# Quantised GELU of a fused attention and feed-forward kernel: grid index taken from PSUM on ScalarE, remainder from PSUM on VectorE

## What was changed

The normalised input is scaled by 256 when it is made, so that the hidden tile comes out of TensorE already multiplied; the projections take the factor out again in the scale of their activation. ScalarE makes `ix` directly from PSUM as bf16, whose eight bits of mantissa at an offset of 12288 round the value to a multiple of 64, the grid. VectorE makes the remainder `hm` directly from PSUM, and rounds it as it writes an integer; `hq` is gone, and with it one of four VectorE instructions of a step. The hidden bank is free for TensorE after `hm`, which waits for `ix` of the same step. The order of VectorE's step becomes slope, `hm`, `yq`. The loads of `w2` are the same in both kernels.

```diff
-                a.activation(xsd..., AF.Sqrt, bias=cep[0:np_, :], scale=1.0)
+                a.activation(xsd..., AF.Sqrt, bias=cex[0:np_, :], scale=1.0 / 65536.0)
...
-        hq = [at("hq%d" % i, FB + 7168 * i, [128, 512], I32) for i in range(3)]
-        hm = [at("hm%d" % i, FB + 7168 * i, [128, 512], F32) for i in range(3)]
+        hm = [at("hm%d" % i, FB + 7168 * i, [128, 512], I32) for i in range(3)]
-        ix = [at("ix%d" % i, FB + 7168 * i + 6144, [128, 512], I16) for i in range(3)]
+        ix = [at("ix%d" % i, FB + 7168 * i + 6144, [128, 512], BF16) for i in range(3)]
...
@@ tensor
                             if g >= 2:
-                                pe.wait_ge(f_hq, g - 1)
+                                pe.wait_ge(f_hm, g - 1)
...
@@ vector
                 def slope(g):
                     v.wait_ge(f_dg, g + 1)
-                    vraw.join(v)
+                    v.wait_ge(f_hm, g + 1)
...
-                    if g < NG:
-                        v.wait_ge(f_w1mm, g + 1)
-                        if g >= 3:
-                            v.wait_ge(f_act, g - 2)
-                        v.tensor_scalar(hq[g % 3][:], ps1(g), 256.0, b1s[:, i:i + 1], ALU.mult, ALU.add
-                                        ).then_inc(f_hq, 1)
                     if 2 <= g < NG + 2:
                         slope(g - 2)
-                    if 1 <= g < NG + 1:
-                        v.wait_ge(f_ix, g)
-                        v.wait_ge(f_hq, g)
-                        vraw.step(v.scalar_tensor_tensor(hm[(g - 1) % 3][:], ix[(g - 1) % 3][:], -64.0,
-                                                         hq[(g - 1) % 3][:], ALU.mult, ALU.add))
+                    if g < NG:
+                        v.wait_ge(f_ix, g + 1)
+                        vraw.join(v)
+                        v.scalar_tensor_tensor(hm[g % 3][:], ps1(g), b1s[:, i:i + 1], ix[g % 3][:],
+                                               ALU.add, ALU.subtract).then_inc(f_hm, 1)
@@ scalar
                     if g < NG:
-                        a.wait_ge(f_hq, g + 1)
+                        a.wait_ge(f_w1mm, g + 1)
                         if g >= 3:
                             a.wait_ge(f_yq, g - 2)
-                        a.activation(ix[g % 3][:], hq[g % 3][:], AF.Copy, bias=-63.0 / 128.0, scale=1.0 / 64.0
+                        a.activation(ix[g % 3][:], ps1(g), AF.Identity, bias=b1i[:, g % FC:g % FC + 1], scale=1.0
                                      ).then_inc(f_ix, 1)
...
-                        a.activation(glo[g % 3][:], ix[g % 3][:], AF.Gelu, scale=0.25)
+                        a.activation(glo[g % 3][:], ix[g % 3][:], AF.Gelu, bias=cg0[:], scale=1.0 / 256.0)
-                        a.activation(ghi[g % 3][:], ix[g % 3][:], AF.Gelu, bias=c25[:], scale=0.25).then_inc(f_act, 1)
+                        a.activation(ghi[g % 3][:], ix[g % 3][:], AF.Gelu, bias=cg1[:], scale=1.0 / 256.0).then_inc(f_act, 1)
```

More of the change, by code:

```diff
@@ L107, in build_nc @@
         cR = at("cR", CONST + 2304, [128, WK], BF16)
-        c25 = at("c25", CONST + 2400, [128, 1], F32)
+        cg0 = at("cg0", CONST + 2400, [128, 1], F32)
+        cg1 = at("cg1", CONST + 2560, [128, 1], F32)
         b1s = at("b1s", CONST + 2432, [128, FC], F32)
@@ L168, in build_nc @@
         f_w1mm = sem("f_w1mm")
-        f_hq = sem("f_hq")
+        f_hm = sem("f_hm")
+        f_b1 = sem("f_b1")
         f_ix = sem("f_ix")
@@ L222, in build_nc @@
         kbs = at("kbs", SM + 3392, [128, 1], F32)
+        cex = at("cex", SM + 3424, [128, 1], F32)
         wtmp = sq[1]
@@ L318, in _ @@
                              in_=Wwin.rearrange("(kc p) j -> p kc j", p=128)).then_inc(s_wwin, 16)
-                gp.memset(c25[:], 0.25)
+                gp.memset(cg0[:], -48.0)
+                gp.memset(cg1[:], -47.75)
+                gp.memset(cex[:], 1e-5 / 65536.0)
                 gp.memset(cep[:], 1e-5).then_inc(s_set, 1)
@@ L400, in _ @@
                 v.tensor_scalar(qbs[:], qbs[:], 0.125, None, ALU.mult)
-                v.tensor_scalar(b1s[:], b1s[:], 256.0, None, ALU.mult).then_inc(s_set, 1)
+                v.tensor_scalar(b1s[:], b1s[:], 256.0, 12288.0, ALU.mult, ALU.add).then_inc(s_set, 1)
                 for i in range(NU + 2):
@@ L413, in _ @@
                 v.wait_ge(w_mm, 1)
-                v.tensor_tensor(wtmp[:, 0:512].rearrange("p (t w) -> p t w", w=2 * H),
-                                PB[:, 0:512].rearrange("p (t w) -> p t w", w=2 * H),
-                                bwb[:].unsqueeze(1).broadcast_to([128, NT, 2 * H]), ALU.add).then_inc(w_in, 1)
+                v.scalar_tensor_tensor(wtmp[:, 0:512].rearrange("p (t w) -> p t w", w=2 * H),
+                                       PB[:, 0:512].rearrange("p (t w) -> p t w", w=2 * H), 1.0 / 256.0,
+                                       bwb[:].unsqueeze(1).broadcast_to([128, NT, 2 * H]), ALU.mult, ALU.add
+                                       ).then_inc(w_in, 1)
                 th = wtmp[:, 512:1024].rearrange("p (t w c a) -> p w t c a", t=NT, w=2, a=2)
@@ L437, in x_dev @@
                         a.wait_ge(x_n, t - 1)
-                    a.activation(xsd[t % 2][0:np_, :], xst[t % 2][0:np_, 13:14], AF.Sqrt, bias=cep[0:np_, :],
-                                 scale=1.0).then_inc(x_sd, 1)
+                    a.activation(xsd[t % 2][0:np_, :], xst[t % 2][0:np_, 13:14], AF.Sqrt, bias=cex[0:np_, :],
+                                 scale=1.0 / 65536.0).then_inc(x_sd, 1)
                 def x_out(t):
@@ L487, in _ @@
                                 a.wait_ge(p_n, l - 3)
-                            a.activation(sv[l % 4][0:np_, :], slot(i)[0:np_, :], AF.Silu).then_inc(p_silu, 1)
+                            a.activation(sv[l % 4][0:np_, :], slot(i)[0:np_, :], AF.Silu, scale=1.0 / 256.0).then_inc(p_silu, 1)
                             if l >= 2:
@@ L497, in _ @@
                                          slot(i)[0:np_, :].rearrange("p (c a d) -> p c a d", a=2, d=D),
-                                         AF.Silu).then_inc(p_silu, 1)
+                                         AF.Silu, scale=1.0 / 256.0).then_inc(p_silu, 1)
                     if i == NU:
@@ L747, in build_nc @@
         yq = [at("yq%d" % i, FB + 7168 * i + 4096, [128, 512], I32) for i in range(3)]
-        ix = [at("ix%d" % i, FB + 7168 * i + 6144, [128, 512], I16) for i in range(3)]
+        ix = [at("ix%d" % i, FB + 7168 * i + 6144, [128, 512], BF16) for i in range(3)]
+        b1i = at("b1i", CONST, [128, FC], F32)
         w2big = at("w2big", W1A, [128, 28 * 1024], BF16)
@@ L932, in whole @@
                                            ).then_inc(f_yq, 1)
+                v.tensor_scalar(b1i[:], b1s[:], -32.0, None, ALU.add).then_inc(f_b1, 1)
                 def out_sum(e):
@@ L990, in _ @@
             def _(a):
+                a.wait_ge(f_b1, 1)
                 for st in range(NG + 3):
```

## What the kernel has to compute

```python
def _L0_ffn_ref(x, w1, b1, w2, b2):          # x here is the layer-normalised input xn
    def float2fix(x, mantissa_bits):         # round to multiples of 2^-8
        s = 2.0 ** mantissa_bits
        return jnp.round(x * s) / s
    def pwlin_gelu_basic(x, mi, mo):
        xq = float2fix(x, mi)
        y = jnp.interp(xq, _PWL_X, _PWL_Y)   # 33 breakpoints on [-4, 4], 0.25 apart, of the exact GELU
        y = jnp.where(xq > 4.0, xq, jnp.where(xq < -4.0, 0.0, y))
        return float2fix(y, mo)
    h = float2fix(jnp.einsum('bsd,df->bsf', x, w1) + b1, 8)
    h = float2fix(pwlin_gelu_basic(h, 8, 8), 8)
    return float2fix(jnp.einsum('bsf,fd->bsd', h, w2) + b2, 8)

xn = _layernorm(x)
# _L0_attn_ref: q, k, v = silu projections of xn, layer norms of q and k per head,
# a soft window of 17 neighbours, then silu(out @ Wout)
x = x + _L0_attn_ref(xn, ...) + _L0_ffn_ref(xn, w1, b1, w2, b2)
```

## The kernel as it stood

| what | value |
|---|---|
| measured time, median of 3 runs | 952.42 us (950.39 to 953.54) |
| profiled execution: time, span of its slowest core | 955.57 us, 954.0 us |
| busy share of the span: PE, DVE, ACT, POOL | 82%, 78%, 59%, 36% |
| chain that ended last: PE, DVE, DMA, issue, ACT | 21%, 18%, 10%, 7%, 3% |
| 440 to 530 us (section 0): busy PE, DVE, ACT, POOL | 72.8, 84.0, 55.8, 55.7 us of 90 |
| 560 to 880 us (sections 1 to 3): busy PE, DVE, ACT, POOL | 306.9, 293.1, 197.0, 114.8 us of 320 |
| undisturbed pair of eight matmuls in sections 1 to 3, in the chain | 1.73 us + 1.73 us |
| granted TensorE clock, 30 to 280, 280 to 440, 560 to 880 us | 0.94, 0.65, 0.96 to 1.00 |

### Profiler output for the unedited kernel

The page is one execution under the profiler, slowest core; times in us unless marked ns, Lnnn a source line. Parts: engine busy times, 40 slices in busy tenths (PEclk is TensorE's granted clock), DMA queues, the critical chain, the costliest instruction groups (busy, mean ns, idle before and its releaser), DMA issues.

```text
span 954.0 us, 17914 instructions; the slowest of 8 cores (931.0 to 954.0 us)
## 1 busy us (share of the span) xinstructions
PE 784.6 (82%) x5808; PEld 380.9 (40%) x5808; DVE 743.4 (78%) x965; ACT 563.9 (59%) x817; POOL 347.7 (36%) x263
## 2 busy tenths in 40 slices
PE   0898898888715566856888899998999989999898
PEld 0344344444414455322333344443434434444343
DVE  2494788888659894729999798899997998999722
ACT  1587788888735564634666566575564665656300
POOL 1131332333286431337665533243332433333100
PEclk9998999999955555979999999999999999999999
DMA  8964244431469722984433432332423415233791
GB/s 176 193 101 111 66 112 100 96 85 45 80 106 150 136 70 56 163 160 153 126 119 121 137 118 78 111 122 78 155 67 100 132 57 166 78 118 91 204 333 71
DMA packets 80955, 113.09 MB, mean 119 GB/s; under 512 B 7744, under 2 KB 56896, under 8 KB 80608
## 3 DMA queue, kind: packets, MB, share of 16 engines
q1 hardware_dynamic: 62768, 83.48, 28.5%
q0 software_dynamic: 15072, 25.23, 18.3%
q10 hardware_dynamic: 3024, 3.24, 1.0%
HBM read 116.15 MB, written 29.39 MB: 153 GB/s over the span
## 4 chain that ended last, share of the span: by engine, by line
PE 21%; DVE 18%; DMA 10%; issue 7%; ACT 3%; DVEq 1%; POOL 0%; SPq 0%; ACTq 0%; POOLq 0%
PE PA L895 11%; DVE ghi L927 6%; PE PB L870 6%; DVE hq L967 5%; DVE hm L974 4%; DMA out<-xe 4%; PE PT L880 4%; DMA res<-xe 3%; DMA xe<-res 2%; ACT ghi L1015 2%; DVE att L981 2%; ACT att L1021 1%; DVE yq L931 1%; DVE xe L940 1%; DVE yo L959 1%
## 5 line engine op out<-in xcount | busy, mean ns | idle before, releaser
L1041 POOL TENSOR_TENSOR ghi<-ghi,glo 128x512 f32<-128x512 f32 x128 | 171.7, 1342 | 262.2 <-ACT ghi L1015 262.2
L870 PE MATMUL PB<-xnT,w1t 128*128 128x512 bf16 x1024 | 245.0, 383 | 4.9 <-DVE hq L967 3.3
L997 ACT ACTIVATE ix<-hq 128x512 int16<-128x512 int32 x128 | 80.7, 630 | 202.1 <-DVE hq L967 202.0
L927 DVE SCALAR_TENSOR_TENSOR ghi<-hm,ghi 128x512 f32<-128x512 f32 x128 | 146.5, 1145 | 18.0 <-POOL ghi L1041 18.0
L870 PEld LDWEIGHTS PB<-xnT,w1t 128*128 128x128 bf16 x1024 | 100.8, 99 | 129.8 <-issue 12.8
L895 PE MATMUL PA<-w2t,hidA 128*128 128x512 bf16 x512 | 124.9, 385 | 7.4 <-DVE yo L959 4.9
L327 POOL TENSOR_TENSOR sv<-sv,bmean 128x1024 f32<-128x1024 f32 (+1 forms) x33 | 62.0, 1895 | 180.3 <-DVE bvar L374 180.3
L967 DVE TENSOR_SCALAR hq<-PB,b1s 128x512 int32<-128x512 f32 x128 | 95.4, 745 | 24.1 <-PE PB L870 23.6
L931 DVE SCALAR_TENSOR_TENSOR yq<-glo,ghi 128x512 int32<-128x512 f32 x128 | 90.4, 706 | 13.3
L974 DVE SCALAR_TENSOR_TENSOR hm<-ix,hq 128x512 f32<-128x512 int16 x128 | 93.4, 730 | 0.0
L1015 ACT ACTIVATE ghi<-ix,c 128x512 f32<-128x512 int16 x128 | 90.4, 706 | 0.0
(11 more groups left out here) (108 smaller groups left out, 1116.5 us busy)
## 6 DMA issues: line engine op xcount, KB each, us to landing
w2t<-w2b SPq DMA_DIRECT2D x100, 256.0 KB, 2.9
xr<-xm SPq DMA_DIRECT2D x16, 512.0 KB, 8.4
w2b<-w POOLq DMA_DIRECT2D x16, 512.0 KB, 7.2
w1t<-w POOLq DMA_DIRECT2D x8, 1024.0 KB, 19.1
xe<-xm SPq DMA_DIRECT2D x32, 256.0 KB, 2.9
res<-xe SPq DMA_DIRECT2D x32, 256.0 KB, 2.5
w2big<-w2b SPq DMA_DIRECT2D x14, 512.0 KB, 11.9
vw<-v_s SPq DMA_DIRECT2D x32, 192.0 KB, 3.6
```

Source lines behind the costliest of these rows:

```text
L870: ins = pe.matmul(ps1(g), w1t[:, (i // 4) * 4096 + kc * 512 + (i % 4) * 128:(i // 4) * 4096 + kc * 512 + (i % 4 + 1) * 128], xnT[:, kc * T ...
L927: vraw.step(v.scalar_tensor_tensor(ghi[g % 3][:], hm[g % 3][:], 4.0, ghi[g % 3][:], ALU.mult, ALU.mult))
L997: a.activation(ix[g % 3][:], hq[g % 3][:], AF.Copy, bias=-63.0 / 128.0, scale=1.0 / 64.0).then_inc(f_ix, 1)
L1041: gp.tensor_tensor(ghi[g % 3][:], ghi[g % 3][:], glo[g % 3][:], ALU.subtract).then_inc(f_dg, 1)
```

## Timing with the edit

Change in run time: -2.6%.

The changed kernel takes 927.5 us (926.1 to 931.5) against 953.0 us, a ratio of 0.9743 with a 95% interval of 0.9705 to 0.9781: faster by 25.5 us. Measured again later, beside a before of 957.2 us, the ratio was 0.9779 (0.9725 to 0.9833). Times and ratios go by the executions in the fast state; those in a slower state, in which the cores of a die show a lower granted clock, are left out.

The account below looks back on a forecast made before the run. The prediction took a two-step loop to pace section 0 after a DMA-held start, and TensorE's matmul pairs sections 1 to 3, with VectorE almost as full. It summed 952 - 9 - 11 = 932 us, range 918 to 946 us.

Parts of the forecast that it names:

- The places that it named: Section 0's steps, and in sections 1 to 3 TensorE's waits for the emptied banks and for the copy.
- its two terms, 9 and 11 us: Gains forecast for the feed-forward part: 9 us in section 0, 11 us in sections 1 to 3.
- 0.45 us a step: Section 0: gain taken between the loop's 0.37 us a step and VectorE's list's 0.75, for some 20 of 32 steps.
- a loop of two steps through TensorE: Section 0: hidden matmuls, copy, index, `hid`, two GELUs, tanh, product, projection; loses one copy per two steps, 0.37 us a step.
- held by DMA: Section 0: the first dozen of 32 steps are held by DMA, so the 9 us counts only some 20 steps.
- TensorE's waits for the emptied banks and for the copy: Sections 1 to 3: 13.0 us for the banks and 3.3 us for the copy; 11 of these 16 us gained.
- a fifth of VectorE's list gone: Sections 1 to 3: with its list shortened so, VectorE should be in time for the banks, hence 11 us gained.
- predicted unchanged: The last stretch of second-layer matmuls alone is as before; no gain counted there.
- The rival: VectorE's new order: remainder waits behind the index, holding the bank; 0.15 us exposed in all 128 steps gives 971 us; slower: 0.06.

## Afterwards

### Why the prediction was right, and where it was off

The forecast was 932 us, 20 us gained; measured were 927.5 us and 25.5 us. The places that it named were right, and its two terms, 9 and 11 us, came close; partly by luck, as errors within them cancelled. What it did not see is that the copy's length and the wait behind it act together.

**The main cause.** The removed copy was two things at once: a long instruction in VectorE's list, and the gate before ScalarE's index. With both put back into the changed kernel the time was 961.6 us, ratio 1.0055 to the kernel before: all of the gain is gone. How much each is worth depends on whether the other is there. The three stages of the feed-forward part took 563.7 us before and 541.3 us changed, in the mean of eight cores. With the whole copy back in the list and nobody waiting for it, and VectorE as busy as before the change (743.5 and 743.4 us), they took 549.9 us; with a copy of one column, 0.21 us long, and the index waiting for it, 548.9 us; with both, 569.6 us. So the list alone costs 8.6 us, the gate alone 7.6 us and the two together 28.3 us: taking away either, while the other stays, gives about 20 us, and taking away the second 8 more. The difference between the two halves is within the noise of these means, and the whole times (941.4 and 939.4 us, 0.9816 and 0.9822 of the kernel before, with intervals that overlap each other and that of the changed kernel) do not tell them apart. Nor is the list quite without a gate: the index also waits until `yq` of three steps earlier has freed its buffer, 125.1 us in all with the whole copy in the list, 44.9 us in the changed kernel. A tied copy adds its own length, and all that stands ahead of it in the list, to the path of every hidden tile, and neither half does that alone.

**Section 0: predicted 9 us from 0.45 us a step, measured 10.2 us.** The prediction read a step of 4.36 us there, gave the removed copy 0.37 to 0.75 us of it, and took 0.45 for 20 steps. The step in the second half fell from 4.39 to 3.84 us, 0.55 us for 16 steps. The loop was named wrongly for the kernel before. It called it a loop of two steps through TensorE; the trace shows one of a single step, which never touches TensorE, because the copy stands in VectorE's list behind the attention's product and the product waits for the tanh. Timeline of the kernel before (start, duration, in us):

```profile
491.71 0.74 DVE L967 TENSOR_SCALAR hq<-PB,b1s 128x512 int32<-128x512 f32 x1
...
492.60 0.63 ACT L997 ACTIVATE ix<-hq 128x512 int16<-128x512 int32 x1 [1.60 <-DVE hq L967]
...
494.79 0.58 ACT L1021 ACTIVATE att<-PT 128x512 f32<-128x512 f32 x1
...
495.47 0.69 DVE L981 SCALAR_TENSOR_TENSOR att<-att,PT 128x512 f32<-128x512 f32 x1 [0.25 <-ACT att L1021]
...
496.07 0.74 DVE L967 TENSOR_SCALAR hq<-PB,b1s 128x512 int32<-128x512 f32 x1
```

Copy, index, `hid`, two GELUs, tanh, product, next copy: 496.07 - 491.71 = 4.36 us. VectorE idles for 0.25 us of it, so the loop and the list are almost equally long, and the gain needed both to shrink. The two-step loop through TensorE that the prediction described is the one of the changed kernel:

```profile
486.10 1.89 PE L889 MATMUL PT<-woB,oT 128*128 128x512 bf16 x8 [0.21 <-DVE att L986]
...
487.82 1.89 PE L879 MATMUL PB<-xnT,w1t 128*128 128x512 bf16 x8
...
489.87 0.69 ACT L1003 ACTIVATE ix<-PB,b1i 128x512 bf16<-128x512 f32 x1 [0.91 <-PE PB L879]
...
492.20 0.58 ACT L1027 ACTIVATE att<-PT 128x512 f32<-128x512 f32 x1
...
492.88 0.69 DVE L986 SCALAR_TENSOR_TENSOR att<-att,PT 128x512 f32<-128x512 f32 x1 [0.18 <-ACT att L1027]
...
493.72 1.46 PE L889 MATMUL PT<-woB,oT 128*128 128x512 bf16 x6 [0.21 <-DVE att L986]
```

From projection to projection two tiles later it is 493.72 - 486.10 = 7.62 us, 3.81 a step, against 3.46 of matmuls. Moving the tanh to the start of ScalarE's step did not shorten it (3.82 us), since the product then waits in VectorE's list behind remainder and `yq`; that list, from the product at 485.28 us to the one at 492.88, two steps on, has no idle time over 0.18 us either, so loop and list are again about equally long. With the whole copy in the list and nobody waiting for it the step was 4.32 us, with a one-column copy and the index waiting for it 4.04 us: in the steady part of section 0 the list's length is the larger part.

**Section 0, what the sum left out.** It counted nothing for the first dozen steps, "held by DMA"; the first 16 tiles gained 5.9 us. And it overlooked that the end of the section gives 3.8 us back (3.0 us in the second profile): the gap between the last projection and the first second-layer matmul grew from 3.4 to 7.2 us. That 9 us came so near to 10.2 is luck: these two terms, both put at nothing, offset each other in part, and 20 steps at 0.45 us come to nearly the same as the 16 at 0.55 us. Timeline of the changed kernel, whose last projection matmuls start at 516.57 us:

```profile
518.23 0.33 SPq L807 DMA_DIRECT2D res<-xe  x1
...
521.72 0.33 SPq L793 DMA_DIRECT2D xe<-xm  x1
522.22 1.92 SPq L814 DMA_DIRECT2D w2t<-w2b  x4
...
526.15 3.51 PE L904 MATMUL PA<-w2t,hidA 128*128 128x512 bf16 x8 [5.97 <-DMA w2t<-w2b]
```

The weights may be loaded once the last projection is done, but they are asked for by the same queue, in order, behind a load (521.72) that waits for a store (518.23) to land. Before, the queue was through in time, and the weights were asked for as the last projection ended:

```profile
531.02 0.33 SPq L784 DMA_DIRECT2D xe<-xm  x1
...
531.56 1.89 PE L880 MATMUL PT<-woB,oT 128*128 128x512 bf16 x8 [0.75 <-DVE att L981]
...
533.54 1.92 SPq L805 DMA_DIRECT2D w2t<-w2b  x4
```

There TensorE's wait for them was 2.4 us. With 30 of the loads of x left out the gap was 3.2 us, the first 16 tiles took 65.7 us and the kernel 917.0 us (0.9557 of the kernel before in that measurement).

**Sections 1 to 3: predicted 11 us, measured 9.1 us.** The places were right: TensorE's waits for the emptied banks and for the copy. All of the gain lies at the five boundaries within these sections, where VectorE empties the four output banks: what they take beyond the usual 3.45 us a step fell from 11.6 to 1.6 us. The forecast took the two waits from the slowest core, which lost more there than the mean (it gained 14.8 us), and 3.3 of its 13.0 us stand behind the last hidden tile, in the next stage. The reason given, a fifth of VectorE's list gone, is half of it: with the list as long as before and the index not waiting for the copy, these sections took 335.0 us, and with a one-column copy and the index waiting for it 337.3 us, against 332.6 changed, 341.7 before and 345.3 with both back. What happens at the first boundary, before and then after (emptying `yo`, hidden matmuls `PB`, index `ix`):

```profile
592.75 1.89 PE L870 MATMUL PB<-xnT,w1t 128*128 128x512 bf16 x8
...
594.37 2.47 DVE L959 SCALAR_TENSOR_TENSOR yo<-PA,b2b 128x512 int32<-128x512 f32 x4
...
596.76 0.74 DVE L967 TENSOR_SCALAR hq<-PB,b1s 128x512 int32<-128x512 f32 x1
...
597.42 1.89 PE L870 MATMUL PB<-xnT,w1t 128*128 128x512 bf16 x8
...
597.65 0.63 ACT L997 ACTIVATE ix<-hq 128x512 int16<-128x512 int32 x1 [3.11 <-DVE hq L967]
```

```profile
581.29 1.89 PE L879 MATMUL PB<-xnT,w1t 128*128 128x512 bf16 x8
...
582.02 2.48 DVE L970 SCALAR_TENSOR_TENSOR yo<-PA,b2b 128x512 int32<-128x512 f32 x4
...
583.34 0.69 ACT L1003 ACTIVATE ix<-PB,b1i 128x512 bf16<-128x512 f32 x1 [1.02 <-PE PB L879]
...
585.07 1.89 PE L879 MATMUL PB<-xnT,w1t 128*128 128x512 bf16 x8
```

Before, the copy stood behind the 2.47 us of emptying, and ScalarE idled for 3.11 us until it came; the hidden matmuls restarted 597.42 - 592.75 = 4.67 us after the last ones, 1.21 us over the pair's 3.46. After, the index runs while VectorE empties the banks, and the interval is 585.07 - 581.29 = 3.78 us. At the four later boundaries the interval before was 5.93 to 7.47 us in this core, and after it stayed at 3.78. The gate thus turned one late stretch of VectorE into a late ScalarE as well. That VectorE then went into the next steps in arrears, and so came later to the next emptying, fits TensorE's longer waits there (1.8 to 2.6 us against 0.6 at the first), but is a reading of the trace.

**The rest, behind the last hidden tile: predicted unchanged, measured 3.1 us shorter.** The second-layer matmuls of the last section are the same, but they start when the last banks are emptied, and that stands behind the last hidden tile on VectorE. From the start of the last hidden matmul to the emptying it was 891.49 - 886.9 = 4.6 us before and 863.30 - 860.6 = 2.7 us after; TensorE's wait there fell from 3.3 to 1.4 us. The prediction had this wait in its 13.0 us, but counted it to sections 1 to 3. The other 1.2 us go with the clock: in the 2 us and the 6 us after the wait (892 to 894 and 894 to 900 us) the granted clock was 0.62 and 0.84 before; after the change (864 to 866 and 866 to 872 us) it was 1.00 in both. To lose the 3.1 us again took both halves of the cause: with the whole copy back and the index waiting for it this stage took 62.5 us, with either half alone 60.1 us, with none 59.6 us.

**The rival.** That the remainder, now behind the index of the same step, would expose its wait did not happen: VectorE idled 91.1 us for the index, spread over steps that had room for it, and TensorE waited 2.8 us for the hidden bank, against 3.3 us for the copy before. No run put the old order back, so what the new order costs by itself stays open; all that changed besides copy and gate cost 5.9 us in the kernel that had both back.

### What to carry to other kernels

An instruction that another engine waits for costs twice: its time in its own list, and everything that stands ahead of it in that list, now and then, on the other engine's clock. Here 745 ns a step alone cost 8.6 us, the wait alone 7.6 us, and both together 28.3 us. Ask of each hand-over whether the receiver could read the source itself, and of each instruction whether the list can do without it; and do not add up what runs with one of the two say, for only the run with both gives the price of the pair. And when a stage gets faster, look at the in-order queue that feeds the next one: here it handed 3.8 us back.

### What the runs showed of the hardware

The remainder instruction's time stopped varying when one of its inputs moved from SBUF to PSUM. Its list before and after (minimum/median/maximum in ns):

```profile
L974 DVE SCALAR_TENSOR_TENSOR hm<-ix,hq x128: 676/679/1769, 384.8 to 894.5; 128x512 f32<-128x512 int16 x128
```

```profile
L979 DVE SCALAR_TENSOR_TENSOR hm<-PB,b1s,ix x128: 750/751/754, 383.3 to 862.0; 128x512 int32<-128x512 f32 x128
```

With two inputs in SBUF it took up to 1769 ns, with one in PSUM never over 754 ns. The Trainium skill, "SBUF — State Buffer", section "Who interferes with whom", states that a VectorE instruction with two SBUF inputs contends with a GpSimd instruction that reads SBUF, and that one with at most one SBUF input, outside the two-port modes, does not. The trace agrees with it: a maximum of 1769 ns against one of 754. The slope product still has two inputs in SBUF and ran for up to 1762 ns after the change; its mean fell from 1145 to 940 ns without an edit of its inputs' place, and GpSimd's difference rose from 1342 to 1511 ns; that part of the wait changed sides is possible, but no run here isolates it.

The low GELU rose from 614 to 712 ns on ScalarE. It had no bias tile before and has one now; the high GELU had one in both kernels (706 and 712 ns). The Trainium skill, "ScalarE: Activation LUTs", section "What ACT_TABLE_LOAD costs", gives about 93 ns for each such pointer operand; the 98 ns here agree, though the type of the input changed as well.
